# Cross-attention and a routed FFN on one core: routing in halves of four batches, with four shared units before the routed blocks

### What does this kernel compute?

```python
x = x + cross_attention(layernorm(x), ctx_1024)       # 16 heads, Wq, Wk, Wv, Wo with biases
h = layernorm(x).reshape(800, 256)
scores = softmax(h @ router_w)                        # 800 x 8
_, sel = top_k(scores + expert_bias, 2)
top = take_along_axis(scores, sel, -1)
routed = sum(top[:, k] * swiglu(h, w1[sel[:, k]], w2[sel[:, k]], w3[sel[:, k]]) for k in (0, 1))
x = x + routed + swiglu(h, sw1, sw2, sw3)             # swiglu: silu(h @ w1) * (h @ w3) @ w2
```

### What does the change do?

Routing is done for batches 0 to 3 and 4 to 7. The first part moves into the last attention iteration (its ranks included), and its one-hots stand behind the normalisation of the last batch's heads, ahead of the addition of its attention output. In that iteration the transposes of batches 4 and 5 move from the first group of heads to the second. POOL splits the weights of experts 4 and 5 only when batch 5 has been normalised, the second piece of expert 5 behind the next reciprocal root. Four shared units instead of two stand before the routed blocks: one ahead of the second part's logits, and the products of the others between its ranks, its identifiers and the gather; ScalarE's and VectorE's lists follow. PSUM places of the small tables change. `ranks` itself only moves.

```diff
@@ -412,8 +412,8 @@
 
         LN2 = [range(0, 2), range(2, HB), range(HB, B - 2), range(B - 2, B - 1), range(B - 1, B)]
         X2 = [range(HB), range(HB, B - 2), range(B - 2, B - 1), range(B - 1, B)]
-        ROUTE = [range(B - 2), range(B - 2, B)]
-        FRONT = 2
+        ROUTE = [range(HB), range(HB, B)]
+        FRONT = 4
         units = [(0, b) for b in range(FRONT)] + [(1, r) for r in range(BLOCKS)] + [(0, b) for b in range(FRONT, B)]
...
@@ -647,16 +647,21 @@
 
             cuts = [0]
 
+            def cut_piece(e, n):
+                upper, lower, raw = weight_parts(e)[n]
+                cuts[0] += 1
+                gp.tensor_copy(upper, raw).then_inc(s_w_hi, 1)
+                gp.wait_ge(s_w_hi, cuts[0])
+                ins = gp.tensor_tensor(lower, raw, upper.bitcast(F32), ALU.subtract)
+                if n:
+                    ins.then_inc(s_w, 1)
+
             def cut_weights(e, shifts=0):
 
                 gp.wait_ge(d_w[e], 48)
-                for n, (upper, lower, raw) in enumerate(weight_parts(e)):
+                for n in range(2):
                     wait_count(gp, s_mp, shifts + n if shifts else 0)
-                    cuts[0] += 1
-                    gp.tensor_copy(upper, raw).then_inc(s_w_hi, 1)
-                    gp.wait_ge(s_w_hi, cuts[0])
-                    ins = gp.tensor_tensor(lower, raw, upper.bitcast(F32), ALU.subtract)
-                ins.then_inc(s_w, 1)
+                    cut_piece(e, n)
 
             for n in range(5):
                 split_k(at(n))
@@ -670,10 +675,13 @@
             cut_weights(2, KC * 5 + 1)
             rstd_of(4, LN2[1])
             cut_weights(3, KC * 6 + 1)
-            cut_weights(4, KC * 7 + 1)
             rstd_of(5, LN2[2])
-            cut_weights(5)
+            gp.wait_ge(s_xn2, LN2[2][-1] + 1)
+            cut_weights(4)
+            gp.wait_ge(d_w[5], 48)
+            cut_piece(5, 0)
             rstd_of(6, LN2[3])
+            cut_piece(5, 1)
             rstd_of(7, LN2[4])
 
...
@@ -863,13 +871,13 @@
                     if g == 0 and i.n == B - 2:
                         logits_transposed(0)
                     if g == 0 and not maxima:
-                        xn2_hi(1)
+                        router_exp(0)
                     if g == 1 and before:
                         evacuate_heads(i.plus(-1))
                     if g == 1 and not maxima:
+                        xn2_hi(1)
+                    if g == 2 and not maxima:
                         logits_transposed(1)
-                    if g == 2 and not maxima:
-                        router_exp(0)
...
@@ -887,24 +895,25 @@
             silu(0)
             xn2_hi(3)
             hidden_hi(0)
-            silu(1)
             act.activation(table_seen[:, 0:1], half_neg[0:1, 0:1], ACT.Exp)
             logits_transposed(2)
             router_exp(1)
+            silu(1)
+            weights_hi(7)
             hidden_hi(1)
-            weights_hi(7)
+            silu(2)
             act.wait_ge(s_ids_mm, 1)
             act.activation(idsT[:, :], ids_bank, ACT.Copy).then_inc(s_ids, 1)
+            silu(3)
+            hidden_hi(2)
             rows_hi(0)
             rows_hi(1)
             for u in range(FRONT, UNITS):
                 silu(u)
-                if u > FRONT:
-                    hidden_hi(u - 1)
+                hidden_hi(u - 1)
                 if u - FRONT + 2 < BLOCKS:
                     rows_hi(u - FRONT + 2)
-                if u > FRONT + 1:
-                    down_lo(u - 2)
+                down_lo(u - 2)
             hidden_hi(UNITS - 1)
 
...
@@ -1160,6 +1190,8 @@
                             pe.wait_ge(s_x2_lo, 1)
                         maximum(0)
                         maximum(1)
+                        if not maxima:
+                            logits_transposes(0)
                         if before:
                             transpose_sums(i.plus(-1))
...
@@ -1168,8 +1200,6 @@
                             pe.wait_ge(s_rw_lo, 1)
                             pe.wait_ge(s_v_ev, 2 * B)
                             logits_of(0)
-                        elif not maxima:
-                            xn2_transposes(1)
                         maximum(2)
                         if project:
                             project_k(i.plus(3), 1)
...
@@ -1194,12 +1224,14 @@
                         else:
                             bank_free = s_o_ev, i.n - 1 + O0
                         transpose_heads(i.plus(-1), bank_free)
+                    if g == 1 and not maxima:
+                        xn2_transposes(1)
                     scores(i, g, 1)
                     maximum(1)
-                    if g == 1 and not maxima:
+                    if g == 2 and not maxima:
                         logits_of(1)
-                    if g == 2 and not maxima:
-                        logits_transposes(0)
+                    if g == 3 and not maxima:
+                        ranks(0)
                     if g == G - 1 and maxima:
                         shift_transpose(i.plus(1), 0)
...
@@ -1312,25 +1323,27 @@
                                    start=False, stop=(c == FC - 1))
                 mm.then_inc(s_dn, 1)
 
+            transpose_sums(at(B - 1))
             xn2_transposes(2)
-            transpose_sums(at(B - 1))
             transpose_heads(at(B - 1), (s_o_ev, B - 1 + O0))
-            ranks(0)
             attn_out(at(B - 1))
             pe.wait_ge(s_w, 1)
             up(0)
-            up(1)
             xn2_transposes(3)
             hidden_transposes(0)
             logits_of(2)
-            hidden_transposes(1)
             ids(0)
             logits_transposes(1)
+            up(1)
             down(0)
-            down(1)
             ranks(1)
+            hidden_transposes(1)
+            up(2)
             ids(1)
             block_rows()
+            up(3)
+            hidden_transposes(2)
+            down(1)
             pe.wait_ge(s_expert, 1)
             chosen_expert = {}
             rows_transposes(0)
@@ -1341,12 +1354,10 @@
                 if routed:
                     chosen_expert[u] = pe.value_load(block_expert[0:1, i:i + 1], min_val=0, max_val=E - 1)
                 up(u, chosen_expert.get(u))
-                if u > FRONT:
-                    hidden_transposes(u - 1)
+                hidden_transposes(u - 1)
                 if u - FRONT + 2 < BLOCKS:
                     rows_transposes(u - FRONT + 2)
-                if u > FRONT + 1:
-                    down(u - 2, chosen_expert.get(u - 2))
+                down(u - 2, chosen_expert.get(u - 2))
...
@@ -1550,10 +1561,6 @@
             normalise_x(s_xn2, 4, LN2[1])
             xn2_lo(0)
             iteration(at(B - 2), project=False)
-            ve.wait_ge(s_o_ev, B - 2 + O0)
-            var_and_eps(LN2[2])
-            normalise(at(B - 2))
-            normalise_x(s_xn2, 5, LN2[2])
...
@@ -1612,6 +1619,7 @@
                 if n == 0:
                     for m in range(KC):
                         ve.wait_ge(d_k[m], 16 * B)
+                    ve.wait_ge(s_pv, G * (B - 1) + PV0)
                 def pairs(t):
                     return t[:, :, :].rearrange("q b k -> q (b k)")[:, first:last]
...
@@ -1683,55 +1691,61 @@
                     ins = ve.tensor_tensor(lower, raw, upper.bitcast(F32), ALU.subtract)
                 ins.then_inc(s_w, 1)
 
+            ve.wait_ge(s_o_ev, B - 2 + O0)
+            var_and_eps(LN2[2])
+            shift_logits(0)
+            normalise(at(B - 2))
+            normalise_x(s_xn2, 5, LN2[2])
+            scores_of(0)
+            top_of(0)
+            choose(0)
             xn2_lo(1)
+            ve.wait_ge(s_chosen, 1)
+            with nc.allow_low_precision(reason="whole numbers up to 4"):
+                ve.tensor_reduce(chosen_sum[:, :], chosen[:, 0:HB, :].rearrange("q b e -> q e b"), AX_X,
+                                 ALU.add).then_inc(s_csum, 1)
             add_attn_out(at(B - 2))
             ve.wait_ge(s_o_ev, B - 1 + O0)
             var_and_eps(LN2[3])
-            shift_logits(0)
+            slots_of(0)
             normalise_x(s_xn2, 6, LN2[3])
-            scores_of(0)
-            top_of(0)
-            choose(0)
             normalise(at(B - 1))
+            onehots(0)
             xn2_lo(2)
-            with nc.allow_low_precision(reason="whole numbers up to 6"):
-                ve.tensor_reduce(chosen_sum[:, :], chosen[:, 0:B - 2, :].rearrange("q b e -> q e b"), AX_X,
-                                 ALU.add).then_inc(s_csum, 1)
-            slots_of(0)
             add_attn_out(at(B - 1))
             ve.wait_ge(s_o_ev, B + O0)
             var_and_eps(LN2[4])
-            onehots(0)
             normalise_x(s_xn2, 7, LN2[4])
             hidden(0)
             xn2_lo(3)
-            hidden(1)
             hidden_lo(0)
-            weights_lo_of(6)
             shift_logits(1)
-            hidden_lo(1)
             scores_of(1)
             top_of(1)
             choose(1)
```

(51 more changed lines are left out.)

### What did one profiled run look like?

How to read it: one execution, slowest core, us unless ns; L and a number is a source line. 1 busy time by engine, 2 the same in 40 slices (tenths; PEclk the granted TensorE clock), 3 DMA queues, 4 the chain that set the end, 5 groups by cost and what they waited for, 6 DMA issues and landing times.

```text
span 310.5 us, 6527 instructions
## 1 busy us (share of the span) xinstructions
PE 239.1 (77%) x2310; PEld 188.1 (61%) x2310; DVE 203.5 (66%) x553; ACT 145.1 (47%) x330; POOL 133.3 (43%) x146
## 2 busy tenths in 40 slices
PE   0299595997958889999697975875519999999960
PEld 0278374876647668777376644654317888888740
DVE  7995646478823677767864685379843566665586
ACT  1266344656625557494453643543204555554310
POOL 8866005140650565646314068001056577763200
PEclk9999778699995999999988995879557999999995
DMA  7909998299799994939689331030013132330153
GB/s 149 249 36 208 207 172 160 84 192 225 107 191 266 171 241 84 246 63 232 109 125 191 111 99 31 4 113 13 1 34 99 56 103 71 97 92 9 30 185 104
DMA packets 41073, 38.51 MB, mean 124 GB/s; under 512 B 4373, under 2 KB 37153, under 8 KB 41042
## 3 DMA queue, kind: packets, MB, share of 16 engines
q1 hardware_dynamic: 39122, 33.83, 51.6%
q0 software_dynamic: 1920, 4.27, 4.8%
HBM read 29.14 MB, written 9.92 MB: 126 GB/s over the span
## 4 chain that ended last, share of the span: by engine, by line
PE 45%; DVE 28%; DMA 11%; SPq 7%; issue 4%; ACT 2%; POOL 1%; POOLq 0%; DVEq 0%; ACTq 0%
PE bank L1284 12%; DVE negm L1416 5%; PE bank L965 4%; PE bank L1307 4%; PE bank L982 4%; PE bank L990 4%; DMA q_parts<-qp 3%; DMA kst<-k_parts 3%; DMA cx<-in_ctx_dram 3%; SPq L479 3%; PE bank L954 3%; SPq L495 3%; PE bank L931 3%; DVE xn L1396 2%; PE bank L1013 2%
## 5 line engine op out<-in xcount | busy, mean ns | idle before, releaser
L1416 DVE TENSOR_REDUCE negm<-bank 100x1 f32<-100x361 f32 x128 | 63.9, 529 | 42.9 <-PE bank L965 42.2
L756 ACT ACTIVATE probs<-bank 128x400 f32<-128x400 f32 x96 | 45.6, 509 | 25.1 <-PE bank L982 24.1
L965 PE MATMUL bank<-kst,qst 115*100 115x361 bf16 x128 | 38.5, 344 | 11.2 <-DVE negm L1416 5.2
L640 POOL TENSOR_TENSOR kr<-kf,kp 128x361 f32<-128x361 f32 x14 | 12.1, 861 | 57.8 <-ACT kp L732 57.8
L982 PE MATMUL bank<-qst,kst 115*128 115x100 bf16 x384 | 34.2, 222 | 2.6 <-ACT qst L748 2.1
L1284 PE MATMUL bank<-w_experts,xTb 128*128 x120 | 32.6, 408 | 0.4 <-issue 0.4
L982 PEld LDWEIGHTS bank<-qst,kst 115*128 115x128 bf16 x384 | 25.0, 105 | 11.8 <-ACT qst L748 4.0
L681 POOL DMA_INDIRECT xg<-xn_rows,row_in x20 | 21.5, 1077 | 22.3 <-DVE row_in L1647 16.5
L1654 DVE TENSOR_TENSOR hid<-bank,sil 128x256 f32<-128x256 f32 (+1 forms) x28 | 11.9, 424 | 24.4 <-ACT sil L796 24.3
L687 POOL DMA_INDIRECT expert_rows<-yr,row_out x20 | 20.2, 1009 | 16.6 <-DVE yr L1674 12.7
L990 PE MATMUL bank<-probs,vaug 128*32 128x100 f32 x768 | 25.1, 262 | 1.2 <-ACT probs L756 1.2
(11 more groups left out here) (190 smaller groups left out, 492.6 us busy)
## 6 DMA issues: line engine op xcount, KB each, us to landing
kst<-k_parts SPq DMA_DIRECT2D x32, 270.8 KB, 5.6
w_experts_raw<-in_L_ffn_w_dram SPq DMA_DIRECT2D x24, 256.0 KB, 5.4
k_parts<-kp SPq DMA_DIRECT2D x14, 270.8 KB, 6.1
cx<-in_ctx_dram SPq DMA_DIRECT2D x8, 256.0 KB, 6.7
yb<-expert_rows SPq DMA_DIRECT2D x8, 200.0 KB
kst<-k_parts SPq DMA_DIRECT2D x16, 90.2 KB, 6.7
qst<-q_parts SPq DMA_DIRECT2D x7, 200.0 KB, 5.7
q_parts<-qp SPq DMA_DIRECT2D x4, 300.0 KB, 5.4
```

Source lines behind the costliest of these rows:

```text
L756: act.activation(probs[g % 2][:, c, :], s_bank[c][:, 0:GQ], ACT.Exp, scale=SCALE).then_inc(s_exp, 1)
L965: pe.matmul(bank[banks[h]][0:SQ, 0:SK], queries(b, 0, ROWS, h), kst[b.odd][0:ROWS, h, 0:SK], start=True, stop=True).then_inc(s_m_mm, 1)
L1416: ve.tensor_reduce(negm[:, h:h + 1, 0], bank[banks[h]][0:SQ, 0:SK], AX_X, ALU.max, negate=True).then_inc(s_m_rd, 1)
```

### How fast was the old version?

| what | value |
|---|---|
| median of three runs | 313.29 us |
| profiled execution | 312.25 us, span 310.5 us |
| TensorE (PE) busy | 239.1 us, 77% of the span |
| VectorE (DVE) busy | 203.5 us, 66% |
| ScalarE (ACT) busy | 145.1 us, 47% |
| POOL busy | 133.3 us, 43% |
| mean granted clock of TensorE | 0.886 of full speed |
| granted clock, 215 to 225 us / 225 to 235 us | 0.56 / 0.50 |
| TensorE busy, 215 to 225 us / 225 to 235 us / 245 to 300 us | 6.54 / 3.28 / 54.69 us |

### What did the forecast say?

Bound by a chain, not an engine's throughput: -3.6 us before the gather and -4.5 at the end gave -8.1, less 0.5 kept back, so 305.7 us, range 302.6 to 309.2.

### Did it help?

New time over old: 0.9887, so faster.

The changed kernel takes 310.30 us (median of four runs, 309.39 to 311.34) against 313.93 us before on the same chip (313.21 to 314.99): ratio 0.9887, 95% interval 0.9841 to 0.9934. It is faster by 1.1%, less than half of what was forecast, and lies outside the range of 302.6 to 309.2 us.

A forecast was written before the change was run, and what follows sets the result against it.

The forecast's parts named there:

- The stop of TensorE for batch 5 goes, and the choice for batches 0 to 3 comes before the heads: Last attention iteration: 2.4 of TensorE's 3.48 us stop for batch 5 go, and 1.4 us of waiting for the heads.
- The first one-hots leave the path, the second part gets longer, and TensorE's units delay the ranks: Heads' transposes to POOL's first gather: -4.5 + 0.9 + 1.5 + 0.8 + 1.5, together +0.2 us.
- 3.6 was forecast (4.5 less 0.9): Behind the last attention output: first one-hots, 4.49 us, leave the path; about 0.9 of eight pairs sticks out of the earlier wait.
- the way through the second one-hots: Behind the last attention output: eight token-choice pairs remain instead of four, 1.5 us more.
- the 0.8 for choosing four batches instead of two: Second part's choice of experts before the gather: four batches instead of two add an estimated 0.8 us.
- the 1.5 for TensorE's units ahead of the second ranks: Before the gather: unit products of TensorE now ahead of the second ranks add another 1.5 us.
- The gather's wait stays as it is: First gather to first routed product: no change, 0 us.
- Two whole shared units leave the end: End, where TensorE works without gaps: two units of 2.25 us leave, 4.5 us less, their work fitting into the gather's wait.
- The loads of the routed rows lose their cover: End of the kernel: final loads of routed rows have less work to hide behind; 0.5 us kept back.
- The way to the slower side: Ahead of the gather: two moved units cost about 9.4 us at low clock, net +1.3, 314.6 us; chance of slower 0.03.

### Why the prediction of 305.7 us was wrong

The direction was right, the sizes were not. From the last shift transposes of the attention to the end the change was to save 7.6 us (8.1, less 0.5 kept back) and saved 3.62. The main cause of the short gain is work that the prediction had not priced in two places. VectorE's choice of experts came to lie beside POOL's weight splits and took 3.00 us longer, and about half of the two moved shared units stayed inside the busy loop of units, 2.31 us of work at whose start the clock was low. A smaller loss is a second weight split of VectorE beside POOL's second gather (0.74 us). By stretches the shortfall of 4.0 us is 1.8 up to the heads of the last batch, 2.4 in the loop, 0.9 in the wait for the gathered rows and 0.1 at the end, less 1.3 by which the way to the gather went better than forecast; without that luck the miss would have been larger.

With the three places mended together in the changed kernel (POOL's splits behind the choice, a down product and the transposes of a unit pulled into the wait, one of VectorE's splits earlier), it took 301.94 us (301.58 to 304.13) instead of 310.30, and the same stretch was 116.18 us instead of 122.15: 2.26 us less up to the heads, 1.52 in the wait for the gathered rows and 2.94 in the loop, with 0.75 lost elsewhere.

Point by point:

- *The stop of TensorE for batch 5 goes, and the choice for batches 0 to 3 comes before the heads: 3.8 us off.* Wrong in size: 2.02 off. The step that failed is that the choice was taken at the price of undisturbed operations. POOL's splits of experts 4 and 5 were released by the normalisation of batch 5, which is just where the choice begins. Its scores, comparisons and sum took 0.81, 1.85 and 1.15 us, where the second choice, of the same size, took 0.19, 0.43 and 0.19: 3.00 us lost. TensorE waited 3.51 us for the operands behind them, in place of the 3.48 it had waited before. With the splits put behind the choice these operations were short again, the wait was 0.24 us, and the stretch to the heads' transposes fell by another 2.42 us, to 15.63. With POOL's order put back as it was before the change, the whole stretch to the end took 122.19 us, as good as the 122.15 of the change: the splits' later place was worth nothing as chosen, since two normalisations were held up there in place of most of the choice (2.82 us instead of 0.72).
- *What held these operations up.* The sum of the comparisons ended at 196.83 us, and POOL's split beside it at 196.79 (195.53 + 1.26). Reductions and maxima between the two, which read one tile, kept their usual times (0.18 and 0.37 us). The Trainium skill's "SBUF — State Buffer", section "SBUF: two separate sides", says that VectorE and POOL share a port pair under an exclusive lock that is held for a whole instruction, and that VectorE needs it for operations with two SBUF inputs beside a POOL operation that reads SBUF. This trace agrees, with the 1.15 us against 0.19 above and the end 0.04 us behind POOL's.
- *The first one-hots leave the path, the second part gets longer, and TensorE's units delay the ranks: +0.2 us.* Better than forecast: -1.08. The one-hots of eight pairs took 3.16 us, near the 3.0 that the rate of the twelve gave. The way up to the last batch's normalisation became 3.24 us shorter, where 3.6 was forecast (4.5 less 0.9), and the way through the second one-hots 1.50 us longer, as forecast. What was too dear in the sum were the 0.8 for choosing four batches instead of two and the 1.5 for TensorE's units ahead of the second ranks: from that normalisation to VectorE's first operation on those ranks it took 8.60 us instead of 8.05, so 0.55 more and not 2.3. The two ran side by side (VectorE's choice from 214.85 to 218.19 us, TensorE's products from 214.81 to 218.87), and the split of expert 6 (1.81 us), which had stood on this way before, had gone behind it.
- *The gather's wait stays as it is: 0.* It grew by 0.90 us. Both of VectorE's late weight splits were put beside the gathers. The second gather took 1.74 us on POOL instead of 1.00, and TensorE, which must transpose the second rows ahead of the first routed product, waited 1.49 us for them. In six profiles, the kernel before and the changed one among them, the first routed product began 2.8 to 3.2 us after the second gather had ended, so the gathers set this stretch. With one split moved back ahead of the second logits, alone, the other one slid onto the second gather, and little was won (6.96 us instead of 7.33). With the other two edits as well the first two gathers took 1.30 and 1.00 us, the remaining split met the third (2.05 us), and this stretch fell from 7.33 to 5.81 us. That is below the 6.43 of the kernel before, whose first gather had also met a split (2.26 us).
- *Two whole shared units leave the end: 4.5 us.* This is the largest miss: 2.06. The step that failed is that the work of both units fits into the gather's wait. Only the products up to the down product of unit 1 and the hidden transposes of unit 2 lay ahead of the loop; both down products of units 2 and 3 and the hidden transposes of unit 3 stood in its first passes, where they took 0.33, 1.28 and 0.70 us, together 2.31 and so nearly all that is missing from the 4.5. With two units in front again the stretch of the units took 67.59 us against 64.92, a gain of 2.67 us for the two units and not 4.5; the median was 312.39 us. (The kernel before, also with two in front, took 66.98: its second routed product took 1.64 us, that of this experiment 2.31, as the low clock lasted longer, with a mean of 0.65 there against 1.00.) With one down product and the transposes pulled into the wait as well, beside the other two edits, the stretch fell to 61.98 us. TensorE was then busy 3.92 of the 5.81 us of the wait instead of 2.80 of 7.33, the loop began at a granted clock of 1.00 (2.4 GHz) instead of a mean of 0.57, and its first routed product took 1.65 us instead of 2.92, which is 1.27 of the 2.94 us. This full clock followed stops of 0.68 and 1.00 us in and behind the wait. The slow first product followed stops of 5.78 us in the kernel before, of 2.51 and 1.49 us in the changed kernel and, with the down product and the transposes pulled in alone and the second rows landing late, of 3.54 us: that the filling alone raises the clock is not shown.
- *The loads of the routed rows lose their cover: 0.5 kept back.* About right: the last stretch grew by 0.64 us, 0.35 of it a wait for those loads.
- *The way to the slower side,* all units' work ahead of the gather at the low clock, did not come about: the stretch from the heads' transposes to the gather became shorter.

What stays open: the scatter of a kernel's runs is as large as each single edit, so the single edits are shown by their stretches, each in one profile, and not by their medians; only the three together are shown by both. The stretch up to the heads took 18.05 us in the changed kernel and 17.98 in the one with two units in front, which leaves it as it is, against 15.63 and 15.79 in the two with the splits behind the choice. For the loop and the wait no edit by itself has such a second profile.

### What carries over to other kernels?

When work moves into a wait, list what every other engine does in that window: here VectorE's small operations paid for POOL's splits, and POOL's gathers for VectorE's. A unit that is spread over a pipelined loop leaves the loop only with all its parts, so count which parts really lie in front of it, pass by pass. And filling a wait of TensorE can pay twice, for the work and for the clock at which the next stage begins, but here the second came only where the stops that were left were short (0.68 and 1.00 us).

### What did the runs show of the hardware that was not expected?

- A gather by indirect DMA takes POOL 1.00 us (1.30 for the first), but 1.74 to 2.35 us when an ordinary two-input fp32 subtraction of VectorE (128 x 1024 and 128 x 512, 1.8 us together) runs beside it, and 3.75 us beside two such splits in a row (the kernel with two units in front, POOL's timeline):

```profile
225.41 3.75 POOL L689 DMA_INDIRECT xg<-xn_rows,row_in  x1 [16.70 <-DVE row_in L1653]
```

The Trainium skill's "SBUF — State Buffer", section "SBUF: two separate sides", tells of such a stop for VectorE's two-port performance modes, and names two-input operations only against POOL operations that read SBUF; here a two-input operation lengthened the gathers too. A gather takes its list of rows from a tile in SBUF (`row_in`), so the rule may cover it; no run here tells whether it is that read which waits.

- POOL's splits themselves kept their times (2.41 us for 128 x 1024 with the choice beside it, 2.36 with the choice out of the way); where the splits met VectorE's choice, it was VectorE that paid. Where the split of expert 5 met VectorE's own split (the three edits together), both paid: POOL's second cast and subtraction took 1.61 and 1.60 us instead of 0.60 and 1.26, VectorE's split 2.65 instead of 1.81.
